# Softmax attention with 32-row score products, paired raw score banks and row maxima written by GpSimd

### Which function is being tuned?

```python
def layernorm(x, g, b): ...            # mean and variance over D
def L1_ffn(x, ln1, ln2, Wq, Wk, Wv, Wo, Wg, W1, b1, W2, b2):      # H = 16, Dh = 8, E = 8, F = 512, K = 2
    h = layernorm(x, ln1_g, ln1_b)
    q = (h @ Wq).reshape(Bb, Ss, H, Dh)
    k = (h @ Wk).reshape(Bb, Ss, H, Dh)
    v = (h @ Wv).reshape(Bb, Ss, H, Dh)
    scores = einsum('bqhd,bkhd->bhqk', q, k) / sqrt(Dh)
    attn = softmax(scores, axis=-1)
    ctx = einsum('bhqk,bkhd->bqhd', attn, v).reshape(Bb, Ss, Dd)
    x = x + ctx @ Wo
    m = layernorm(x, ln2_g, ln2_b)
    ...                                # top 2 of 8 experts, gelu between W1 and W2, weighted sum
    return x + moe_out

x = x + 0.5 * L0_ffn(layernorm(x))     # ternary weights
x = x + L0_attn(layernorm(x))          # the mixer: two cumulative memories and a gate
x = x + 0.5 * L0_ffn(layernorm(x))
x = x + 0.5 * L1_ffn(x, ...)           # softmax attention and experts
x = x + L1_attn(layernorm(x))          # linear attention
x = x + 0.5 * L1_ffn(x, ...)           # softmax attention and experts again
```

### What does the change do?

The zeroed copy of the keys and the memset and the copies that fill it are gone: a score product now takes only the 32 rows that its head owns, of both operands. The raw scores stand in two PSUM tensors of two banks each; two products of two heads fill one, and one VectorE instruction takes the two negated row maxima of 1024 elements. The bank `misc` is gone: the shift takes a turn in the ring of the three low banks, and the turned values take a turn in the raw pairs. The maxima are written into the query columns by GpSimd, which does the split of the expert weights in between (first softmax phase alone), in 6 parts before and 4 parts after each half group. ScalarE does all copies of the shift and of the values, the probabilities have 24 slots where they had 16, and the value products are issued at other steps. TensorE runs fifteen filler products (`keep_busy`) into the value bank in the first steps of a phase.

```diff
@@ -134,18 +134,24 @@
...
-    def split(self, pool, e):
-        m = self.m
+    PARTS = 4 * E
+    def part(self, pool, n):
+        m, (e, k) = self.m, divmod(n, 4)
...
         w1_hi, w1_lo, w2_hi, w2_lo = [tile3(w[:, e, :], NF) for w in (m.w1_hi, m.w1_lo, m.w2_hi, m.w2_lo)]
...
+        if k == 0:
...
+            pool.tensor_tensor(w1_hi, w1, again(m.zero_bf[:, :], NF), ALU.add).then_inc(self.high.sem, 1)
+        elif k == 1:
+            pool.tensor_tensor(w2_hi, w2, again(m.zero_bf[:, :], NF), ALU.add).then_inc(self.high.sem, 1)
+        elif k == 2:
+            pool.wait_ge(self.high.sem, self.high.at(2 * e + 1))
+            pool.tensor_tensor(w1_lo, w1, w1_hi, ALU.subtract).then_inc(self.low.sem, 1)
+        else:
+            pool.wait_ge(self.high.sem, self.high.at(2 * e + 2))
+            pool.tensor_tensor(w2_lo, w2, w2_hi, ALU.subtract).then_inc(self.low.sem, 1)
...
@@ -441,7 +447,6 @@
...
             pool.memset(m.v_wide[:, :, :, DH:DH + 1], 1.0).then_inc(v_one.sem, 1)
-            pool.memset(m.kz[:, :, :, :], 0.0).then_inc(constants.sem, 1)
...
@@ -794,24 +799,25 @@
...
-    STEPS = NG * 16
-    HALF = 8
-    HALVES = STEPS // HALF
-    AHEAD = HALF
-    SHIFT_LAG = 6
-    VALUE_LAG = (18, 20, 22, 24)
-    TAKE, TURN, DIVIDE = 26, 29, 30
-    SHIFT_AT = 3
-    EXPAND_AT = (None, -6, -4, -2)
-    KEYS_ALONE_AT = (None, 2, 18, 34)
+    PAIRS_IN_HALF = NT
+    HALVES = 2 * NG
+    STEPS = HALVES * PAIRS_IN_HALF
+    AHEAD = PAIRS_IN_HALF
+    SHIFT_AT = 1
+    SHIFTED_LAG = 3
+    VALUES_AT = tuple(8 * g + 9 + 2 * i for g in range(NG - 1) for i in range(NT)) + \
+        tuple(8 * NG + 1 + i for i in range(NT))
+    COPY_AT = tuple(8 * g + 16 for g in range(NG - 1))
+    TURN_AT = tuple(8 * g + 18 for g in range(NG - 1))
+    PROB_RING = 6
+    SPLITS_BEFORE, SPLITS_EACH = 6, 4
...
-        raw = [ctx.enter_context(nc.psum_tensor(f"{tag}raw{i}", [P, S], F32)) for i in range(3)]
+        raw = [ctx.enter_context(nc.psum_tensor(f"{tag}raw{i}", [P, 2, S], F32)) for i in range(2)]
...
         av = ctx.enter_context(nc.psum_tensor(tag + "av", [P, S], F32))
-        misc = ctx.enter_context(nc.psum_tensor(tag + "misc", [P, S], F32))
...
-        prob = sb("prob", [P, 16, S])
+        prob = sb("prob", [P, GH * PROB_RING, S])
...
@@ -880,15 +885,36 @@
...
+        def step(m):
+            half = m // PAIRS_IN_HALF
+            return half // 2, half, m % PAIRS_IN_HALF, half % 2 * 2
+        def shift_turn(half):
+            return 9 * half - 2 * (half > 0)
+        def low_turn(m, place):
+            return 1 + 2 * m + place + (m + 1) // PAIRS_IN_HALF - ((m + 1) // PAIRS_IN_HALF == HALVES)
+        def raw_turn(m):
+            return m + sum(m >= t + AHEAD + 1 for t in TURN_AT)
+        def values_turn(g):
+            return min((TURN_AT + (STEPS,))[g] + AHEAD + 1, STEPS) + g
+        def prob_slot(g, i):
+            return GH * ((NT * g + i) % PROB_RING)
+        k_bank, q_bank = low[0][:, :], low[1][:, :]
...
+        out_bank = [raw[0][:, 0, :], raw[0][:, 1, :], raw[1][:, 0, :], av[:, :]]
...
@@ -907,9 +933,28 @@
...
-            if weights is not None:
-                for e in range(E):
-                    weights.split(pool, e)
+            def write_max(half):
+                pool.wait_ge(raw_taken.sem, raw_taken.at(raw_turn(PAIRS_IN_HALF * (half + 1) - 1) + 1))
+                if half >= 2:
+                    pool.wait_ge(shift_ps.sem, shift_ps.at(half - 1))
+                g, first = half // 2, half % 2 * 2
+                own = slice(first, first + 2)
+                maxima = mx[:, :, GH * g + first:GH * g + first + 2]
+                pool.tensor_copy(m.m_split[:, half % 2, :, own, 24], maxima).then_inc(mh_done.sem, 1)
+                pool.wait_ge(mh_done.sem, mh_done.at(half + 1))
+                pool.tensor_tensor(m.m_split[:, half % 2, :, own, 25], maxima, m.m_split[:, half % 2, :, own, 24],
+                                   ALU.subtract).then_inc(ml_done.sem, 1)
+            def split_weights(first, last):
+                for n in range(first, min(last, weights.PARTS if weights is not None else 0)):
+                    weights.part(pool, n)
+            split_weights(0, SPLITS_BEFORE)
+            for half in range(HALVES):
+                write_max(half)
+                split_weights(SPLITS_BEFORE + SPLITS_EACH * half, SPLITS_BEFORE + SPLITS_EACH * (half + 1))
...
@@ -937,75 +982,32 @@
...
-            def keys_alone(g):
-                dve.wait_ge(k1_done.sem, k1_done.at(g + 1))
-                for j in range(GH):
-                    rows = slice(HC * j, HC * (j + 1))
-                    dve.tensor_copy(m.kz[rows, j, g, :], k1[rows, g, :]).then_inc(kz_done.sem, 1)
-            def row_max(n):
...
-                dve.tensor_scalar(m.m_split[:, half % 2, :, own, 24], maxima, -1.0, None, ALU.mult)\
...
+                dve.tensor_tensor(parts[:, 1, :], bank, parts[:, 0, :], ALU.subtract).then_inc(done.sem, 1)
+            def row_max(m):
+                g, half, i, first = step(m)
+                h = GH * g + first
+                dve.wait_ge(s1_ps.sem, s1_ps.at(m + 1))
+                dve.tensor_reduce(mx[:, i, h:h + 2], raw[raw_turn(m) % 2][:, :, :], AX.X, ALU.max, negate=True)\
+                    .then_inc(raw_taken.sem, 1)
...
+                t = raw[values_turn(g) % 2][:, 0, :].rearrange("p (t h c) -> p t h c", t=NT, c=HC)
...
-                                  t[:, :, :, 0:DH], rec[:, :, :].unsqueeze(3).to_broadcast([P, NT, GH, DH]),
-                                  ALU.mult).then_inc(ctx_done.sem, 1)
-            def last_q2():
-                half = HALVES - 1
-                dve.wait_ge(q2_ps.sem, q2_ps.at(half + 1))
-                dve.wait_ge(s2_ps.sem, s2_ps.at(HALF * (half - 1)))
...
+                                  t[:, :, :, 0:DH], rec[:, g, :, :].unsqueeze(3).to_broadcast([P, NT, GH, DH]),
+                                  ALU.mult).then_inc(raw_taken.sem, 1)
...
-            keys_alone(0)
-            for t in range(-AHEAD, STEPS):
...
+            for t in range(-AHEAD, TURN_AT[-1] + 1):
...
                     row_max(t + AHEAD)
-                for g in range(1, NG):
...
-                    last_q2()
-                if t % 16 == DIVIDE % 16 and t > 16:
-                    if t // 16 == NG - 1:
-                        take_last_but_one()
-                    divide(t // 16 - 1)
+                if t in TURN_AT:
+                    divide(TURN_AT.index(t))
...
@@ -1038,62 +1040,65 @@
...
             def to_q2(half):
-                act.wait_ge(q2_ps.sem, q2_ps.at(half + 1))
+                act.wait_ge(shift_ps.sem, shift_ps.at(half + 1))
...
-                    act.wait_ge(s2_ps.sem, s2_ps.at(HALF * (half - 1)))
-                act.activation(q2[:, half % 2, :], misc[:, :], ACT.Copy).then_inc(q2_done.sem, 1)
-            def exponentials(n):
-                act.wait_ge(s2_ps.sem, s2_ps.at(n + 1))
...
-                act.activation(prob[:, GH * i + j, :], low[n % 3][:, :], ACT.Exp).then_inc(exp_done.sem, 1)
+                    act.wait_ge(s2_ps.sem, s2_ps.at(2 * PAIRS_IN_HALF * (half - 1)))
+                act.activation(q2[:, half % 2, :], low[shift_turn(half) % 3][:, :], ACT.Copy)\
+                    .then_inc(low_taken.sem, 1)
+            def exponentials(m):
+                g, half, i, first = step(m)
+                if NT * g + i >= PROB_RING:
+                    act.wait_ge(av_part.sem, av_part.at(NT * g + i - PROB_RING + 1))
+                for place in range(2):
+                    act.wait_ge(s2_ps.sem, s2_ps.at(2 * m + place + 1))
+                    act.activation(prob[:, prob_slot(g, i) + first + place, :], low[low_turn(m, place) % 3][:, :], ACT.Exp)\
+                        .then_inc(low_taken.sem, 1)
...
-            for t in range(-AHEAD, STEPS + SHIFT_LAG):
...
+            for t in range(STEPS + SHIFTED_LAG):
+                if t in COPY_AT:
+                    take_values(COPY_AT.index(t))
+                if t >= SHIFTED_LAG:
+                    exponentials(t - SHIFTED_LAG)
+                if t % PAIRS_IN_HALF == SHIFT_AT and t < STEPS:
+                    to_q2(t // PAIRS_IN_HALF)
...
@@ -1102,124 +1107,138 @@
...
-            def scores_for_max(n):
...
-                    pe.wait_ge(max_done.sem, max_done.at(n - 2))
-                pe.matmul(raw[n % 3][:, :], q1[:, g, i * P:(i + 1) * P], m.kz[:, j, g, :],
-                          start=True, stop=True).then_inc(s1_ps.sem, 1)
+                turn = raw_turn(m)
+                if turn >= 2:
+                    pe.wait_ge(raw_taken.sem, raw_taken.at(turn - 1))
+                for place in range(2):
+                    rows = slice(HC * (first + place), HC * (first + place + 1))
+                    last = pe.matmul(raw[turn % 2][:, place, :], q1[rows, g, i * P:(i + 1) * P], k1[rows, g, :],
+                                     start=True, stop=True)
+                last.then_inc(s1_ps.sem, 1)
+            def wait_for_low(turn):
```

(133 more changed lines are left out.)

79 lines of the change are left out of this document (21 added, 58 removed).

### Where does the old version spend its time?

One profiled execution on the slowest core, in us unless ns is written; L12 is line 12 of the kernel. 1 busy time (PEld: TensorE's weight loads), 2 busy tenths in 40 slices (PEclk: granted clock), 3 DMA queues, 4 the chain that ended last, 5 costly groups with the idle time before them and its releaser, 6 DMA issues. The chain is left out here.

```text
span 374.6 us, 5744 instructions; the slowest of 8 cores (369.4 to 374.6 us)
## 1 busy us (share of the span) xinstructions
PE 294.5 (79%) x2148; PEld 159.2 (42%) x2148; DVE 258.7 (69%) x626; ACT 204.1 (54%) x355; POOL 108.1 (29%) x119
## 2 busy tenths in 40 slices
PE   0576545873989998399998599787999985699995
PEld 0431433321323322257876398432232322267764
DVE  2699966579999961458756464659998833389564
ACT  1146200441748875298886212046876872698882
POOL 1589422999930000222212204230000000022121
PEclk9998555887799999679999768999999999699999
DMA  5429300000000000000000000000000000000001
GB/s 74 93 66 279 112 0 2 1 2 0 0 0 2 2 0 0 2 1 2 3 2 0 2 0 3 2 0 0 2 0 2 2 2 0 0 2 2 2 1 30
DMA packets 11947, 6.46 MB, mean 17 GB/s; under 512 B 3176, under 2 KB 10896, under 8 KB 11920
## 3 DMA queue, kind: packets, MB, share of 16 engines
q1 hardware_dynamic: 11920, 6.10, 6.6%
HBM read 5.83 MB, written 0.26 MB: 16 GB/s over the span
## 5 line engine op out<-in xcount | busy, mean ns | idle before, releaser
L1061 ACT ACTIVATE s_prob<-s_low 128x512 f32<-128x512 f32 x128 | 70.0, 604 | 33.4 <-PE s_low L1160 33.3
L952 DVE TENSOR_REDUCE s_mx<-s_raw 128x1 f32<-128x512 f32 x128 | 80.7, 683 | 9.1 <-PE s_raw L1131 8.6
L1131 PE MATMUL s_raw<-m_kz,s_q 128*128 128x512 bf16 x128 | 49.2, 398 | 14.9 <-DVE s_mx L952 11.0
L1298 DVE TENSOR_TENSOR e_h_lo<-e_h_full,e_h_hi 128x512 bf16<-128x512 f32 x48 | 34.2, 729 | 24.6 <-ACT e_h_full L1401 24.6
L1160 PE MATMUL s_low<-s_q,m_kz 128*128 128x512 bf16 x128 | 48.3, 392 | 3.2 <-ACT s_q L1053 2.3
L1394 ACT ACTIVATE e_h_hi<-e_hid,m_b 128x512 bf16<-128x512 f32 x64 | 44.8, 699 | 10.0 <-PE e_hid L1423 9.9
L896 POOL TENSOR_TENSOR s_rs<-s_va,m_half_pow 128x2 f32<-128x2 f32 (+1 forms) x10 | 7.6, 766 | 130.1 <-DVE s_va L1025 118.0
L1401 ACT ACTIVATE e_h_full<-e_hid,m_b 128x512 f32<-128x512 f32 x64 | 45.0, 703 | 0.0
L1437 PE MATMUL e_yps<-m_w_hi,e_h_hi 128*128 128x128 bf16 x232 | 39.7, 219 | 3.1 <-POOL e_h_lo L1480 3.1
L1480 POOL TENSOR_TENSOR e_h_lo<-e_h_full,e_h_hi 128x512 bf16<-128x512 f32 x16 | 18.7, 1170 | 74.7 <-ACT e_h_full L1401 74.7
L1439 PE MATMUL e_yps<-m_w_hi,e_h_lo 128*128 128x128 bf16 x232 | 39.7, 219 | 0.0
(11 more groups left out here) (336 smaller groups left out, 550.6 us busy)
## 6 DMA issues: line engine op xcount, KB each, us to landing
w_raw<-in_L_ffn_W SPq DMA_DIRECT2D x16, 256.0 KB, 6.2
m_x<-in_L_attn_x SPq DMA_DIRECT2D x1, 256.0 KB, 3.2
mx_phases<-in_L_attn_pos_phases SPq DMA_DIRECT2D x1, 256.0 KB, 8.5
out_x<-m_x SPq DMA_DIRECT2D x1, 256.0 KB, 2.3
m_w_g<-in_L_attn_Wg SPq DMA_DIRECT2D x1, 128.0 KB, 4.2
mx_w_raw<-in_L_ffn_weight SPq DMA_DIRECT2D x1, 64.0 KB, 2.7
m_ffn_bias<-in_L_ffn_bias SPq DMA_DIRECT2D x1, 64.0 KB, 7.7
m_w_pv<-in_L_attn_Wpv SPq DMA_DIRECT2D x1, 64.0 KB, 4.7
```

Source lines behind the costliest of these rows:

```text
L952: dve.tensor_reduce(mx[:, i, GH * g + j:GH * g + j + 1], raw[n % 3][:, :], AX.X, ALU.max)\
L1061: act.activation(prob[:, GH * i + j, :], low[n % 3][:, :], ACT.Exp).then_inc(exp_done.sem, 1)
L1131: pe.matmul(raw[n % 3][:, :], q1[:, g, i * P:(i + 1) * P], m.kz[:, j, g, :], start=True, stop=True).then_inc(s1_ps.sem, 1)
L1298: dve.tensor_tensor(h_lo[:, e % 2, c, :], h_full[:, c, :], h_hi[:, e % 2, c, :], ALU.subtract)\
```

### How fast was the old version?

| | us |
|---|---|
| time, median of 3 runs | 377.81 (376.47 to 406.6) |
| the profiled execution's own time | 376.6 |
| span of its slowest core | 374.6 |
| spans of the 8 cores | 369.4 to 374.6 |
| TensorE busy | 294.5 (79%) |
| VectorE busy | 258.7 (69%) |
| ScalarE busy | 204.1 (54%) |
| GpSimd busy | 108.1 (29%) |

### What was expected?

VectorE was taken to pace the old softmax loops; the new order was put at about 12.7 us a group. 377.8 - 16 (groups) - 4 (first key copies) + 4 (new stalls) was rounded to 362 us, range 350 to 374.

### Did it help?

The kernel now needs 2.7% less time.

The changed kernel takes 367.04 us (median of 4 runs, 365.47 to 368.05) against 377.25 us: a ratio of 0.9732, with a 95% interval of 0.9681 to 0.9783. One of the four runs behind the 377.25 us took 406.6 us in a slower state with a lower clock, and the ratio leaves it out. The kernel is faster by 10 us, where 15.8 were forecast; the time lies inside the range of 350 to 374 us.

The account below looks back on a forecast made before the run.

Parts of the forecast that it names:

- VectorE was the pace in the first phase: First softmax loop: VectorE sets the pace, as TensorE's longest wait, 20.6 us, is for row maxima.
- a 1024-wide maximum takes 1.22 us: Softmax maxima: one 1024-wide PSUM operation takes 1.22 us, against 2 x 0.68 before.
- the forecast 2.0 us less: Both softmax phases: a group of sixteen scores gets 2.0 us shorter, 16 us over eight groups.
- 14.7 us of VectorE for a group of sixteen scores: Old softmax loop: maxima 16 x 0.68, key copies 4 x 0.47, written maxima 1.3, division 0.54 us.
- the 12.7 us that were forecast for the new order: New softmax loop: about 12.7 us a group, as pairs of 32-row scores in different rows should overlap.
- TensorE's 13.3 us a group: New softmax loop: matmuls 32 x 0.215, values 4 x 1.05, shifts 1.6, turning 0.6 us, if nothing overlaps.
- GpSimd's share as a new stall: New softmax loop: GpSimd writes maxima between weight parts of 1.15 us each, within 4 us for all new stalls.
- the way to slower: Softmax loops: TensorE's clock falls with 32-row tiles and two-ring waits; nine us more a loop, near 395 us; slower 0.10.
- 10.3 us a group: New softmax loop: VectorE needs 8 x 1.22 for maxima plus 0.54 us for division.
- ScalarE 11.5: New softmax loop: ScalarE needs 16 x 0.604 us and three copies of about that length a group.
- 2 in the first key copies: Ahead of each softmax loop: the first key copies, 1.9 us, go; some 4 us in all.

### Why was the prediction right, and where it was wrong?

**The outcome.** The kernel went from 377.25 to 367.04 us. The main cause is that VectorE's work on SBUF (the key copies and the written maxima) no longer stands beside long GpSimd work. The first softmax phase, in which GpSimd splits the expert weights, fell from 80.7 to 71.3 us, and the mixer, which lost a 7 us memset of GpSimd, from 65.8 to 62.9. In the kernel before, with nothing changed but the splits moved out of that phase, it fell from 80.7 to 69.2 us by itself. Before, the first phase was 12.3 us longer than the second; now it is 1.6 us longer, with the splits still in it. With the memset alone put back into the changed kernel, the mixer rose from 62.9 to 66.4 us and the time from 367.0 to 370.7. The second softmax phase, with no splits beside it, rose from 68.4 to 69.7 us.

**Right: VectorE was the pace in the first phase, and a 1024-wide maximum takes 1.22 us.** In the first phase a group of sixteen scores, a quarter of the phase's maxima, took 14.7 us in the kernel before and 12.7 after, so the forecast 2.0 us less. The wide maximum took 1.219 us, for two of 0.68 that it replaces. The key copies went, as said. But why the first phase was the slower one, the splits beside VectorE's copies and writes, was not in the prediction.

**Wrong in size: 14.7 us of VectorE for a group of sixteen scores, so 2.0 us less in each of eight groups and 16 us in all.** This is the step that failed. The 14.7 was built from means over both phases, 0.47 us for a key copy and 1.3 us for the writes of a group. The trace holds two kinds of each: 0.28 us undisturbed and up to 1.13 us beside a split for the copies, 0.19 and up to 1.15 us for a write. It also took the 0.68 us duration of a maximum for the distance between two, which the busy time puts at 80.7 / 128 = 0.63 us. In the second phase, undisturbed, 64 maxima ran from 251.3 to 301.3 us on core 3, and that is 12.5 us a group. So the second phase stood under the 12.7 us that were forecast for the new order already, and there was no 2.0 us a group to win in it: its groups went from 12.5 to 12.6 us. The 12.7 us for the new order were met as measured, 12.7 and 12.6 us in the two phases, but through a clock that the sum had left at full. With the clock held up by twelve more filler products a phase, a group took 11.9 us, and the second phase 66.9 us, 1.5 us under the old one. TensorE's 13.3 us a group for the case that nothing overlaps was too long as well: with score products over all 128 rows, whose pairs do not overlap, a group took 12.2 us at full clock.

**Wrong in sign: GpSimd's share as a new stall.** The prediction charged 4 us for new stalls, the splits between the written maxima among them. GpSimd wrote the maxima in 0.22 and 0.24 us each, in the phase with splits as in the one without, and taking this work and the key copies off VectorE there was the source of the gain: on core 3 of the kernel before, the copies took 6.1 us more and the writes 4.0 us more in the first phase than in the second. Key copies of 1.13 us in the trace of before, about as long as a split, showed it already. The Trainium skill, "SBUF — State Buffer", section "SBUF: two separate sides", says that VectorE, in some of its forms, and GpSimd take turns on one port pair for a whole instruction; the trace agrees, with those copies of 1.13 us beside splits of 1.15 to 1.2, and of 0.28 us without.

**Left out: the memset.** It stood in the diff and was not priced. Put back alone, it lengthened the mixer by 3.5 us.

**Left out of the sum: the clock, named only as the way to slower.** It came in part. In the second loop all cores had 0.98 to 1.00 before, and 0.90 to 0.95 after, with about 7 us at 0.50 on the fastest core and 14 on the slowest. That costs about 3 us a phase: when twelve more filler products a phase kept the clock at 1.00 and 0.99, the second went from 69.7 to 66.9 us and the first from 71.3 to 68.0. The prediction named 9 us a phase, and blamed 32-row tiles together with waits. It is not the waits: with score products over all 128 rows VectorE still waited 12.1 us a phase for raw scores, and the clock was 1.00 on every core. Those products differ in two ways, in the rows that they use and in that pairs no longer overlap, and the shares of the two are not measured apart; yet in the changed kernel TensorE was busy for 19.3 us of 20 and the clock stayed at 0.50, so being busy is not enough. The Trainium skill, "TensorE: Matmul & The Clock Gate", section "What's actually happening", says that the slow clock is the default and that activity releases it; the runs agree, as half of the value products cut to 32 of 512 columns, beside the added fillers, cost 12.5 us and sent the second phase's clock from 1.00 to 0.73.

**Why the new loop is not shorter at full clock.** The prediction's sums give VectorE 10.3 us a group and ScalarE 11.5 (by durations; exponentials overlap, and 66.7 us busy for 128 is 0.52 us each, not 0.604), but VectorE stands idle 10.6 us a phase ahead of the maxima even with the added fillers. A value step of 1.06 us (four value products) stands in front of the next pair of raw scores in TensorE's order, and there are only two pairs of banks. With score products over all 128 rows, cutting 6.2 us of value work out of a phase took 5.9 us from its time, in one run. For the 32-row form itself this is argued from the order of its trace and not shown, since there the same cut drops the clock.

**In sum:** -9.4 in the first softmax phase, -2.9 in the mixer, +1.3 in the second and +0.6 in the rest are -10.4 us, as means over the cores, for 10.2 measured. That the time lies in the forecast range is in part luck: 8 us in the groups and 2 in the first key copies were forecast for each phase, less 4 for stalls. The first phase gave 9.4, the second lost 1.3, and the memset, which was in no term, gave about 3.

### What carries over to other kernels?

Where one engine's instruction has a mean well above its median, cut the sum by stage before using it: here the mean of the key copies, 0.47 us, mixed undisturbed instructions of 0.28 with ones that waited for GpSimd. Two phases of the same code that take 80.7 and 68.4 us say where a change can win before any sum does, and nearly all of the difference was the price of GpSimd's work (11.5 us of 12.3). After narrowing TensorE's tiles, look at the granted clock of every core, and try a few full-width filler products before taking more work away.

### What did the runs show of the hardware that was not expected?

- Less work for TensorE made the kernel slower by 12.5 us (359.8 to 372.3 us, with half of the value products cut short): the granted clock of the two softmax phases fell from about 1.00 to 0.76 and 0.73.
- Score products over all 128 rows, which do not overlap, made a slightly faster kernel than 32-row ones, which do: 363.4 us against 367.0.
- TensorE was busy for 19.3 us of 20 with 32-row scores and value products among them, and the clock stayed at 0.50.
- Beside one GpSimd memset of 6.95 us, four VectorE instructions in a row ended only when it was done, three of them one column wide and recorded with 7.0 to 7.1 us; without it these took 0.16 to 0.23 us.
- The clock falls at another moment on each core: in one execution of the changed kernel the first loop took 69.4 us on one core and 74.0 on another, at mean clocks of 0.93 and 0.84.
